# Local attention: query and key tiles exchanged between partition blocks by SBUF transfers, and one mask product for both heads

### What does this kernel compute?

```python
DIM, DEPTH, HEADS, DIM_HEAD, WINDOW, INNER, B, N = 128, 2, 8, 64, 64, 512, 2, 1024
def rotate_half(x):
    x1, x2 = jnp.split(x, 2, axis=-1)
    return jnp.concatenate([-x2, x1], axis=-1)
def rotary_xpos(q, k):
    ...
    q = q * cos * scale + rotate_half(q) * sin * scale
    k = k * cos / scale + rotate_half(k) * sin / scale
    return (q, k)
def local_attention(q, k, v):
    ...
    sim = jnp.einsum('bhwid,bhwjd->bhwij', bq, bk)
    mask = (i < j) | (i > j + WINDOW) | (j == -1)
    sim = jnp.where(mask, -jnp.finfo(sim.dtype).max, sim)
    attn = jax.nn.softmax(sim, axis=-1)
    out = jnp.einsum('bhwij,bhwjd->bhwid', attn, bv)
    ...
def _layer(x, wqkv, qs, ksc, wo, lg, lb, w1, b1, w2, b2):
    h = shift_token(x)
    q, k, v = jnp.split(h @ wqkv, 3, axis=-1)
    ...
    q, k = l2norm(q) * qs, l2norm(k) * ksc
    q, k = rotary_xpos(q, k)
    x = x + local_attention(q, k, v) @ wo
    ...
```

### What does the change do?

The projection `b` and its exchanged weights are gone. ScalarE copies `a` from PSUM to one of two SBUF tiles (`RAW`) ahead of its square; SyncE issues four SBUF-to-SBUF transfers for each item, each of 32 partitions x 512 values (64 KB), that put block p ^ 1 in the place of block p; VectorE multiplies the exchanged tile by the sine table in place, one slot later than before, and GpSimd adds it as before, one slot later. The mask of both heads is one product with 256 columns, the band broadcast over the heads, at the first head only. The load of the weights of the layer after the block moves into SyncE's stream of swaps, at group 7.

```diff
@@ -165,8 +164,7 @@
             o = np.zeros((384, 128), a.dtype)
             o[:HID] = a
             return kt(o)
-        out = [("q", 512, lambda: w()[:, :512]), ("qs", 512, lambda: w()[:, :512][:, sw]),
-               ("k", 512, lambda: w()[:, 512:1024]), ("ks", 512, lambda: w()[:, 512:1024][:, sw]),
+        out = [("q", 512, lambda: w()[:, :512]), ("k", 512, lambda: w()[:, 512:1024]),
                ("v", 512, lambda: w()[:, 1024:]), ("wo", 512, lambda: kt(i[p + "wo"][l])),
                ("w1", 768, w1), ("w2", 384, w2), ("b1", 6, b1), ("b2", 1, lambda: col(i[p + "b2"][l])),
                ("lg", 1, lambda: col(i[p + "ln_g"][l])), ("lb", 1, lambda: col(i[p + "ln_b"][l])),
@@ -399,6 +397,7 @@
         H16 = ctx.enter_context(nc.sbuf_tensor("H16", [128, 1320], BF16))
         TP = sb("TP", 8 * 512)
         SM = sb("SM", 384)
+        RAW = [sb("RAW0", 512)[:, :], sb("RAW1", 512)[:, :]]
         LNS = sb("LNS", 144)
         MBT = ctx.enter_context(nc.sbuf_tensor("MBT", [128, 1024], BF16))
         SV = sb("SV", 6 * 64)
@@ -1461,7 +1461,7 @@
         OB = AR[:, 23552:25600].rearrange("p (r t) -> p r t", r=4)
         RN = SM[:, 128:256]
         NM = [SM[:, 8 + 8 * i:14 + 8 * i] for i in range(8)]
-        PROJ = [("q", "qs", "sq", "sqs", "tqc", "tqs", QH), ("k", "ks", "sk", "sks", "tkc", "tks", KH)]
+        PROJ = [("q", "sq", "sqs", "tqc", "tqs", QH), ("k", "sk", "sks", "tkc", "tks", KH)]
         ITEMS = [(r, z) for z in (1, 0) for r in range(4)]
         SLOTS = range(-16, 142)
         UNITS = 128
@@ -1487,7 +1487,6 @@
                 for j, at in enumerate((0, 1, 2, 3, 5, 6, 9, 10)):
                     if n == at:
                         first += [("a", g, j)]
-                        second += [("b", g, j)]
                 second = [("norm", g, j) for j, at in enumerate((2, 3, 4, 4, 6, 7, 10, 11)) if n == at] + second
                 if n == 11:
                     first += [("turn", g, 0)]
@@ -1565,10 +1564,6 @@
                         r, z = ITEMS[j]
                         mm(e, bank(k), (Wg(PROJ[z][0])[:, ts_(r)], h[:, cs(c)])).then_inc(*F.head_mm.up((s, g, j)))
                         free[k] = F.head_cos.on((s, g, j))
-                    if name == "b":
-                        r, z = ITEMS[j]
-                        mm(e, bank(k), (Wg(PROJ[z][1])[:, ts_(r)], h[:, cs(c)])).then_inc(*F.head_mm_turned.up((s, g, j)))
-                        free[k] = F.head_sin.on((s, g, j))
                     if name == "norm":
                         r, z = ITEMS[j]
                         w.wait_ge(*F.head_squared.on((s, g, j)))
@@ -1609,11 +1604,12 @@
                 c, r, i = unit(u)
                 z, sv, top, P = c % 2, score_at(u), c % 2 == 0 and i == 0, slice(64 * g, 64 * g + 64)
                 q, k = QH[P, r, z, ts_(i)], KH[P, r, z, :]
-                e.matmul(sv[:, g, :], H["I"], H["BAND0" if top else "BAND"], start=True, stop=False)
-                e.matmul(sv[0:64, g, 0:64], q[:, 0:64], k[:, 128 * i:128 * i + 64], start=False, stop=top)
+                if g == 0:
+                    e.matmul(bank(u % 2, 256), H["I"], H["BAND0" if top else "BAND"].unsqueeze(1).to_broadcast([128, 2, 128]), start=True, stop=False)
+                e.matmul(sv[0:64, g, 0:64], q[:, 0:64], k[:, 128 * i:128 * i + 64], start=False, stop=(g == 1 and top))
                 if not top:
-                    e.matmul(sv[0:64, g, 64:128], q[:, 0:64], k[:, 128 * i - 64:128 * i] if i else KB[P, r, :], start=False, stop=True)
-                return e.matmul(sv[64:128, g, :], q[:, 64:128], k[:, ts_(i)], start=False, stop=True)
+                    e.matmul(sv[0:64, g, 64:128], q[:, 0:64], k[:, 128 * i - 64:128 * i] if i else KB[P, r, :], start=False, stop=(g == 1))
+                return e.matmul(sv[64:128, g, :], q[:, 64:128], k[:, ts_(i)], start=False, stop=(g == 1))
 
             def values(u, part):
                 c, r, i = unit(u)
@@ -1705,6 +1701,9 @@
                         if 8 * g + j >= 4:
                             w.wait_ge(*F.head_norm.on((s, g, j - 4) if j >= 4 else (s, g - 1, j + 4)))
                         w.wait_ge(*F.head_mm.on((s, g, j)))
+                        if 8 * g + j >= 2:
+                            w.wait_ge(*swap_in[(j - 2) % 4].on((s, g, j - 2) if j >= 2 else (s, g - 1, j + 6)))
+                        copy(e, RAW[j % 2], bank(at[x])).then_inc(*F.head_raw.up((s, g, j)))
                         e.activation(slot(j % 4), bank(at[x]), ACT.Square).then_inc(*F.head_squared.up((s, g, j)))
                     if name == "v":
                         w.wait_ge(*F.head_v.on((s, g, j)))
@@ -1763,18 +1762,11 @@
                 for item in first + second:
                     name, g, j = item
                     c = g % 4
-                    if name in ("a", "b"):
+                    if name == "a":
                         r, z = ITEMS[j]
-                        _, _, s1, s2, tc, tsn, dst = PROJ[z]
-                        pos = cs(g % 2)
-                        if name == "a":
-                            w.wait_ge(*F.head_squared.on((s, g, j)))
-                            stt(e, dst[:, r, g % 2, :], bank(at[item]), W(g)(s1), W(g)(tc)[:, pos], ALU.mult, ALU.mult).then_inc(*F.head_cos.up((s, g, j)))
-                        else:
-                            if 8 * g + j >= 4:
-                                w.wait_ge(*F.head_sum.on((s, g, j - 4) if j >= 4 else (s, g - 1, j + 4)))
-                            w.wait_ge(*F.head_mm_turned.on((s, g, j)))
-                            stt(e, slot(4 + j % 4), bank(at[item]), W(g)(s2), W(g)(tsn)[:, pos], ALU.mult, ALU.mult).then_inc(*F.head_sin.up((s, g, j)))
+                        _, scale, _, table, _, dst = PROJ[z]
+                        w.wait_ge(*F.head_squared.on((s, g, j)))
+                        stt(e, dst[:, r, g % 2, :], bank(at[item]), W(g)(scale), W(g)(table)[:, cs(g % 2)], ALU.mult, ALU.mult).then_inc(*F.head_cos.up((s, g, j)))
                     if name == "norm" and j in (3, 7):
                         z = ITEMS[j][1]
                         rn = RN[:, 64 * (g % 2) + 32 * z:64 * (g % 2) + 32 * z + 32]
@@ -1800,6 +1792,11 @@
                         stt(e, x[:, cs(c)], bank(at[item]), W(g)("b2"), x1[:, cs(c)], ALU.add, ALU.add).then_inc(*done.up((s + g // 4, c)))
                         if g < 4:
                             shift_dve(e, w, (s, 0, g + 4), x, done.on((s, g)), c)
+                for name, g, j in l1f_dense(u - 2)[0] if u > -15 else []:
+                    if name == "a":
+                        _, _, scale, _, table, _ = PROJ[ITEMS[j][1]]
+                        w.wait_ge(*swap_in[j % 4].on((s, g, j)))
+                        stt(e, slot(4 + j % 4), slot(4 + j % 4), W(g)(scale), W(g)(table)[:, cs(g % 2)], ALU.mult, ALU.mult).then_inc(*F.head_sin.up((s, g, j)))
                 first, second = l1f_dense(u)
                 gated(first)
                 if 0 <= u - 2 < UNITS:
@@ -1824,12 +1821,13 @@
                     w.wait_ge(*F.win_recip.on((s, u - 1)))
                     e.tensor_tensor(pw, pw, nm[:, 4:6].unsqueeze(2).to_broadcast([128, 2, 128]), ALU.mult).then_inc(*F.win_p.up((s, u - 1)))
                 first, second = l1f_dense(u - 1) if u > -16 else ([], [])
-                for name, g, j in second:
-                    if name == "b":
+                for name, g, j in l1f_dense(u - 2)[0] if u > -15 else []:
+                    if name == "a":
                         r, z = ITEMS[j]
-                        d = PROJ[z][6][:, r, g % 2, :]
+                        d = PROJ[z][5][:, r, g % 2, :]
                         w.wait_ge(*F.head_sin.on((s, g, j)))
                         e.tensor_tensor(d, d, slot(4 + j % 4), ALU.add).then_inc(*F.head_sum.up((s, g, j)))
+                for name, g, j in second:
                     if name == "ln":
                         drain(ln_pool(e, w, (s, g), [g % 4]))
                 if 0 <= u < UNITS and u % 32 == 1:
@@ -1845,6 +1843,20 @@
                         c = q % 4
                         w.wait_ge(*F.geglu_x.on((s + 1, c)))
                         e.tensor_tensor(X[:, cs(c)], X[:, cs(c)], big(0)[:, cs(c)], ALU.add).then_inc(*x_done[c].up(s + 1))
+
+        def l1f_sp(e, w, s):
+            for g in range(8):
+                if g == 7:
+                    for c in ALL:
+                        w.wait_ge(*F.geglu_x.on((s, c)))
+                    load(e, s + 2)
+                for j in range(8):
+                    done, into = swap_in[j % 4], slot(4 + j % 4)
+                    w.wait_ge(*F.head_raw.on((s, g, j)))
+                    if 8 * g + j >= 4:
+                        w.wait_ge(*F.head_sum.on((s, g, j - 4) if j >= 4 else (s, g - 1, j + 4)))
+                    for p in range(4):
+                        e.dma_start(into[32 * p:32 * p + 32, :], RAW[j % 2][32 * (p ^ 1):32 * (p ^ 1) + 32, :]).then_inc(*done.up((s, g, j), 16))
         PROB = [AR[:, 4 * 2048 + 1024 * i:4 * 2048 + 1024 * i + 1024] for i in range(3)]
```

(8 more changed lines are left out.)

### Where does the old version spend its time?

How to read it: one execution, slowest core, us unless ns; L and a number is a source line. 1 busy time by engine, 2 the same in 40 slices (tenths; PEclk the granted TensorE clock), 3 DMA queues, 4 the chain that set the end, 5 groups by cost and what they waited for, 6 DMA issues and landing times.

```text
span 5233.0 us, 64908 instructions
## 1 busy us (share of the span) xinstructions
PE 4440.5 (85%) x24314; PEld 2126.1 (41%) x24314; DVE 2890.3 (55%) x6761; ACT 2598.6 (50%) x4746; POOL 1262.8 (24%) x1940
## 2 busy tenths in 40 slices
PE   7888769999898889999885657788886998959989
PEld 4222335555522246555551224455553333423333
DVE  3888345555378845554235995444544663256622
ACT  4487533444358853444446333555554664326642
POOL 1100123322210023222122673111113002430024
PEclk8799878999779989988787888899996998969989
DMA  1100100000010000000000000000000000010000
GB/s 45 25 18 9 45 33 1 1 1 4 6 53 17 9 33 1 1 4 1 5 10 0 0 0 8 8 15 8 15 34 18 21 16 1 3 40 21 15 1 8
DMA packets 23451, 72.72 MB, mean 14 GB/s; under 512 B 6873, under 2 KB 6873, under 8 KB 21857
## 3 DMA queue, kind: packets, MB, share of 16 engines
q1 hardware_dynamic: 23136, 68.57, 4.4%
HBM read 42.33 MB, written 1.05 MB: 8 GB/s over the span
## 4 chain that ended last, share of the span: by engine, by line
PE 64%; DVE 17%; ACT 10%; POOL 4%; issue 3%; SPq 1%; DMA 0%; POOLq 0%; DVEq 0%; ACTq 0%
PE PS L446 31%; PE PS L984 7%; PE PS L931 6%; DVE SM L1058 6%; DVE AR L2269 3%; PE PS L963 2%; ACT AR L453 2%; ACT TP L492 2%; PE PS L2453 2%; PE PS L1613 2%; DVE AR L450 2%; PE PS L1626 1%; POOL SV L522 1%; PE PS L1624 1%; PE PS L1616 1%
## 5 line engine op out<-in xcount | busy, mean ns | idle before, releaser
L446 PE MATMUL PS<-AR,WS 128*128 128x512 f32 (+1 forms) x2368 | 1212.3, 646 | 82.0 <-DVE AR L450 34.6
L1058 DVE TENSOR_REDUCE SM<-PS 128x1 f32<-128x512 f32 (+3 forms) x1792 | 1028.9, 627 | 249.6 <-PE PS L931 156.5
L1032 ACT ACTIVATE AR<-PS 128x1024 f32<-128x1024 f32 (+3 forms) x896 | 825.8, 934 | 327.1 <-PE PS L966 161.4
L453 ACT ACTIVATE AR<-PS 128x512 f32<-128x512 f32 (+6 forms) x745 | 422.9, 578 | 583.2 <-PE PS L446 417.2
L931 PE MATMUL PS<-AR 51*128 51x512 bf16 (+3 forms) x1792 | 524.0, 388 | 163.7 <-DVE SM L1058 99.4
L446 PEld LDWEIGHTS PS<-AR,WS 128*128 128x128 f32 (+1 forms) x2368 | 438.6, 201 | 540.4 <-issue 400.3
L1694 ACT ACTIVATE AR<-PS,SM 128x128 f32<-128x128 f32 x512 | 230.0, 453 | 640.4 <-DVE SM L1757 637.3
L984 PE MATMUL PS<-AR 128*32 128x512 f32 (+3 forms) x3584 | 442.0, 566 | 1.3 <-ACT AR L1032 0.9
L931 PEld LDWEIGHTS PS<-AR 51*128 51x128 bf16 x1792 | 129.6, 94 | 676.7 <-DVE SM L1058 476.7
L963 PE MATMUL PS<-AR 51*128 51x512 bf16 (+3 forms) x1792 | 383.4, 363 | 11.8 <-ACT AR L1032 11.0
L1755 DVE TENSOR_REDUCE SM<-PS 128x2 f32<-128x256 f32 x256 | 108.7, 425 | 429.5 <-PE PS L1616 427.1
(11 more groups left out here) (306 smaller groups left out, 7509.2 us busy)
## 6 DMA issues: line engine op xcount, KB each, us to landing
AR<-AR SPq DMA_DIRECT2D x768, 32.0 KB
WS<-wall SPq DMA_DIRECT2D x4, 4166.5 KB, 12.6
WS<-wall SPq DMA_DIRECT2D x8, 902.5 KB, 4.6
WS<-wall SPq DMA_DIRECT2D x2, 3334.5 KB, 11.0
WS<-wall SPq DMA_DIRECT2D x1, 2384.0 KB, 8.3
WS<-wall SPq DMA_DIRECT2D x1, 1543.5 KB, 6.4
AR<-pad SPq DMA_DIRECT2D x88, 12.0 KB
WS<-wall SPq DMA_DIRECT2D x2, 516.0 KB, 3.4
```

Of the source, the lines that this page charges most:

```text
L446: t = e.matmul(o, l, r, start=(n == 0), stop=(n == len(pairs) - 1))
L453: return e.activation(o, i, ACT.Copy, scale=1.0)
L1032: e.activation(pv[:, :, off:512], sv[:, :, off:512], ACT.Exp, scale=scale).then_inc(*F.at_exp.up((s, u, p2)))
L1058: e.tensor_reduce(mh[:, at, k0 // 512:k0 // 512 + 1], bank(ring(n + g), m), AX.X, ALU.max, negate=True).then_inc(*F.at_max.up((s, k, i, rr ...
```

### How long did it take before?

| what | value |
|---|---|
| time, median of 3 runs | 5238.73 us (5233.0 to 5240.66) |
| time of the profiled execution | 5234.84 us |
| its span | 5233.0 us |
| its mean granted TensorE clock | 0.877 of full speed |
| TensorE (PE) busy | 4440.5 us, 85% |
| VectorE (DVE) busy | 2890.3 us, 55% |
| ScalarE (ACT) busy | 2598.6 us, 50% |
| GpSimd (POOL) busy | 1262.8 us, 24% |
| moved by DMA | 72.72 MB |

### What was expected?

TensorE was taken to bound the steady local attention, at a granted clock of 0.93. From 5239 us, about 156 us removed (projections 118, masks 38) and 26 us added gave 5109 us, range 5065 to 5185.

### Did it help?

Change in run time: -2.3%.

| | before | after |
|---|---|---|
| time, median | 5239.03 us (5233.0 to 5240.66, 4 runs) | 5115.73 us (5115.13 to 5116.02, 4 runs) |
| ratio, with its 95% interval | | 0.9767 (0.975 to 0.9783) |
| profiled execution, its span | 5234.84 us, 5233.0 us | 5115.79 us, 5114.0 us |
| mean granted TensorE clock | 0.877 | 0.867 |
| TensorE busy | 4440.5 us | 4285.7 us |

The change takes 123 us off; 5109 us was forecast. TensorE's clock as a whole is lower than before, and the table by stretches shows where. The windows of the kernel after: the stretch that answers to the earlier trace rows, then the slots ahead of the first unit, the first 49 us of units and all units of the first pass (columns: window, its length, busy us with the number of instructions of PE, PEld, DVE, ACT and POOL, the granted clock, DMA share, GB/s).

The account below looks back on a forecast made before the run.

Parts of the forecast that it names:

- The direction and its ground: Local attention: TensorE, busy 97.54 of 100 us, sets the time, so work leaving its stream leaves the time; faster 0.86.
- the mask: Local attention units: 256 second mask products removed, 0.15 us net a unit, 38 us saved.
- the projections: TensorE's stream: 128 exchanged projections removed, 0.86 us of the chain each, 110 us, or 118 at the granted clock.
- the division of 110 us by the old clock: Steady stretch of local attention: the removed projections' 110 us become 118 us at the granted clock of 0.93.
- The costs of the exchange, charged 26 us: Added by the exchange: 8 us a pass ahead of the first unit, and 10 us for VectorE and uncovered waits.
- 16 us on transfers in the slots ahead of the first unit: Slots ahead of the first unit: no attention hides transfers, two RAW tiles allow two items under way; 8 us a pass.
- 10 us on VectorE waiting for late ones: VectorE waiting on late transfers, plus waits uncovered by TensorE's shorter slots (score to exponential to transposes): 10 us.
- The way to a slower kernel: 128 slots with an item: transfers over two slots late stop VectorE and idle TensorE, 1.8 us each, 5339 us; slower 0.09.

### Why the prediction came out in its range, with two of its terms wrong

The kernel went from 5239 to 5116 us, 123 us faster, and 5109 was forecast, within 5065 to 5185. The direction and its ground are right: in the local attention TensorE sets the time (busy for 566.6 of 579 us of units before), and the time fell because work left its stream. That the size came out is luck: the mask was put 42 us too low and the projections 50 us too high, and the two misses cancelled.

The main cause of the gain is that the second mask product is gone. With the mask change alone the kernel took 5156 us, 80 us less; the exchange in place of the second projections brought the other 41 us, and alone it brought nothing (5232 us, ratio 0.9993 with an interval up to 1.0002). The two halves are not independent, as the prediction had them: put behind the exchange, the mask change is worth 117 us (5232 to 5116). In either order it is the larger one. The prediction had it the other way round, 118 us for the projections and 38 for the mask.

**The mask, counted as 38 us, is worth 80.** The prediction read 0.16 us for the second mask, 0.20 us in place of 0.06 for the score product behind it, and 0.06 us by which the first mask grows. These make 0.16 + 0.14 - 0.06 = 0.24 us a unit, 61 us for 256 units and 66 at the clock of 0.93 that it used. It counted 0.15 us, gave no reason for it, and didn't divide this term by the clock. That is the step that failed. A unit takes 1.60 us of the chain at full clock before and 1.41 us after, 0.19 us less, and busy time times clock over a whole pass gives 29 us of work for 128 units, 0.23 us each. Two passes make 58 us at full speed, 65 us at a clock of 0.89. The rest is that TensorE's idle time fell by 2.8 us a pass and the granted clock rose from 0.89 to 0.90 (475 us of work a pass, 12 us in all, as good as the rounding of the clock). After each mask of 128 x 128 the first score product, on a 64 x 64 part of the array, took 0.20 us where the next took 0.06. The Trainium skill, TensorEngine Tiling (Array Packing), under Key Properties, says that a change of the tiling mode drains the engine. The 0.20 us agree with it for the change back from the mask; no run shows what the change into the mask costs apart from the mask itself.

**The second projections, counted as 118 us, are worth 68.** Their work did leave: the full-speed work among the units fell from 475 us (with unread copies of these products put back into the changed kernel) to 420 us a pass. But the time fell only from 5184 to 5116 us. The step that failed here is the division of 110 us by the old clock, as if the clock were a constant of the stretch. With these 128 x 512 products in the stream of the changed kernel it was 0.90 among the units, without them 0.86; with two mask products a unit it was 0.88 with them and 0.81 without. So the exchange alone took 56 us of full-speed work out of a pass and only 14 us of busy time. At 0.90 a pass of the changed kernel would have needed 420 / 0.90 = 467 us of busy time in place of 489, so the clock took 22 us a pass, 44 in all. Idle time that grew from 21.9 to 27.4 us a pass took another 11. These two are the 50 us that are missing, to within the rounding of the clock.

**Idle time is only a part of what brought the clock down.** With two mask products a unit it doesn't explain the difference: TensorE was idle for 21.1 us of the first pass at a clock of 0.81 with the exchange alone, and for 21.1 us at 0.88 with the unread projections put back. With the exchange alone TensorE was busy for 48.74 of the first 49 us of units and ran at 0.52, that is, at 1.2 GHz for nearly all of it; with the unread projections back it ran at 0.79 in that place. (It entered these 49 us at the lower level: in the 36 us ahead of them it was busy for 28.94 us at 0.69; before the change for 29.34 of 32 us at 0.91.) And from 1010 to 1027 us it ran at 0.51 while busy for 16.99 of 17 us, right behind 7 us at 1.00 without a gap.

In the changed kernel itself, with one mask product a unit, the gaps do count. A low stretch follows the gap of 1.9 us at 871 us:

```profile
860.00:870.00 10.00, 10.00 (x113) 6.66 (x113) 6.20 (x18) 6.22 (x19) 3.18 (x5) 1.00 0.24 54
870.00:875.00 5.00, 3.08 (x24) 1.56 (x27) 4.19 (x13) 0.99 (x4) 1.80 (x2) 0.57 0.00 0
875.00:880.00 5.00, 5.00 (x41) 2.99 (x43) 2.66 (x9) 1.59 (x5) 0.61 (x1) 0.50 0.00 0
```

Taking out the longest gaps (1.75 to 2.0 us, once a group) gave 17 us and raised the clock by 0.01 to 0.02. With the second half of the layer norm moved as well, TensorE was idle for 17.7 us of a pass in place of 27.4 and the clock was 0.89, with no projection put back; with the projections put back it was 0.90, at 21.9 us idle. So in this form either of the two gives back most of the clock, and how much of its fall is due to each stays open.

The Trainium skill, TensorE: Matmul & The Clock Gate, Part 1, says that the array's clock is gated by how busy the engine has been, the lower of two levels being the default. These traces agree on the two levels, and they show that the profile's busy share doesn't tell which one will be granted: the kernel before was busy for 98.60 of the 100 us from 1100 to 1200 us at 0.97, and the kernel with the exchange alone for 48.74 of 49 us at 0.52. What in the stream counts was not taken apart further; it is shown only that putting the dense products back restores the clock, and that merging the masks raises it with the exchange (0.81 to 0.86) as without it (0.89 to 0.90).

**The costs of the exchange, charged 26 us, came to 28 with one mask product a unit and 38 with two, but not where they were charged.** The 28 us are 5184 less 5156: the changed kernel with unread projections against the mask change alone, which have the same work on TensorE and the same clock among the units, 0.90; the units of a pass take 550 and 547 us in place of 537. The 38 us are 5275 less the 5238 us of the kernel before. The prediction put 16 us on transfers in the slots ahead of the first unit, and 10 us on VectorE waiting for late ones and on waits that shorter slots uncover. With no transfers at all the kernel took 5115 us, and with four buffers for them 5118: the transfers land in 2.0 us and cost nothing that can be measured, to within the 16 us by which single runs without them stray from their median. The slots ahead of the first unit did grow by 4 us a pass (8 were charged), and without transfers the first mask product came at 811.2 us, not 816.9, but no gain showed in the time of the kernel.

Most of the cost sits in the order of VectorE's stream. The sine multiply comes one slot later, so that of a group's last item falls into slot 12, beside the steps of the query's root and ahead of the multiply that frees TensorE's bank; there the multiply itself took 0.66 us, and a product of the root step took 1.13 us in place of 0.18, beside GpSimd's addition of the same item. TensorE waited 11.9 us a pass there, 2.2 before, and 11.7 with the unread projections back. Moving the root steps one slot on cut it to 4.1 us and the time to 5098 us. The shorter slots did uncover another wait, that for the layer norm: 7.8 us a pass, 3.5 with the unread projections back, 1.2 before.

**The way to a slower kernel** in the prediction, VectorE held up by transfers that are two slots late, did not occur: VectorE has no wait for a transfer among its waits in the units of the first pass. The way in which the exchange alone gained nothing, a fall of the clock with the engine fully busy, was not among its cases.

### What carries over to other kernels?

When work is taken from an engine whose clock is granted, price it at the clock of a stretch like the one that will be left, not of the one that is there; and check by putting the work back unread: 110 us of TensorE work cost 68 us in one form of this kernel and 43 in the other (5275 against 5232). Where small products in a part of the array alternate with whole-array ones, count the change between them and not only the product, and use the sum of the pieces that you have read, not a rounder one. A saving shown for a bundle of changes should be split before it is explained: here the smaller-looking half gave two thirds, and the other half alone gave nothing. When a step is moved by one slot to wait for data, look at which slot it lands in on the in-order engine, and what runs beside it on the others: two later moves by one slot gave 17 and 13 us more.

### What did the runs show of the hardware that was not expected?

- With the exchange alone TensorE stayed at a granted clock of 0.52 for 49 us while busy for 48.74 of them; with 128 x 512 products put back into the same slots it was granted 0.79.
- Four transfers of 64 KB an item, 512 in all, from SBUF to SBUF, landed in 2.0 us each (median) and brought the DMA share among the units from 0.01 to 0.13 without any change of the time that could be measured (5115.4 us without them, 5107 to 5131; 5115.7 us with them).
- At full clock the first 64 x 64 product behind a mask of 128 x 128 holds the chain for 0.20 us, the next ones for 0.06.
- A VectorE product of 128 x 32 values in SBUF that takes 0.18 us in the middle took 1.13 to 1.14 us at seven places of a pass, each time when it started just behind a GpSimd addition of 128 x 512 values (1.26 us) and ended with it.
